# Three steps between the two layers of an expert tile, and transposes three steps ahead in two banks

## What was changed

The lag between the layers goes from two to three steps. The transposes run three steps ahead of the first layer, not two, and alternate between the bank of `rank` and a new bank, so that a transpose waits for the copy of two tiles before. VectorE weighs an output before it takes the next tile. TensorE gets a wait of its own for the silu that frees a bank of `h`. `TRAIL`, by which the scatters follow the gathers, goes from 7 to 9 with the lag.

```diff
@@ -1110,7 +1110,8 @@
 
 SLOTS = 3
 STEPS = 6
-LAG = 2
+LAG = 3
+AHEAD = 3
 TILES = (B * L * 2 + E * (P - 1)) // P
 TURNS = -(-TILES // STEPS)
 TRAIL = 2 * LAG + SLOTS
@@ -1188,7 +1189,7 @@
 
         rank = bank("rank")
         table = bank("table")
-        tp = rank
+        tp = [rank, bank("tp1")]
         hb = [bank(f"h{s}") for s in range(SLOTS)]
         yb = [table, bank("y1"), bank("y2")]
 
@@ -1416,7 +1417,7 @@
                 s = k % SLOTS
                 e = dve.value_load(texp_i[0:1, bass.ds(t, 1)], min_val=0, max_val=E - 1)
                 dve.wait_ge(tp_full, t + 1)
-                dve.tensor_copy(xt[s][:].rearrange("p a b -> p (a b)"), tp[:].bitcast(F16)[:, 0:4 * P])
+                dve.tensor_copy(xt[s][:].rearrange("p a b -> p (a b)"), tp[k % 2][:].bitcast(F16)[:, 0:4 * P])
                 if after:
                     dve.wait_ge(y_free, t - STEPS + 2)
                 dve.tensor_scalar(gate[k % STEPS][:], got[s][:].bitcast(F32)[:, bass.ds(e + D, 1)], MID_DOWN, None,
@@ -1434,8 +1435,8 @@
                                          op0=ALU.mult, op1=ALU.add).then_inc(y_free, 1)
 
 
-            take(0, 0, after=False)
-            take(1, 1, after=False)
+            for t in range(AHEAD):
+                take(t, t, after=False)
 
             done(dve.tensor_scalar(early[:], iota_t.rearrange("p (n s) -> p n s", s=SLOTS)[:, :, 0], first[:, E - 1:E], None,
                                    ALU.is_lt))
@@ -1443,20 +1444,20 @@
             dve.tensor_scalar(early_i[:], early_n[:], 16.0, 16.0, ALU.mult, ALU.max).then_inc(early_done, 1)
 
             for t in range(STEPS):
-                take(t + 2, t + 2, after=t + 2 >= STEPS)
                 if t >= LAG:
                     weigh(t - LAG, t - LAG, (t - LAG) // SLOTS, after=t - LAG >= SLOTS)
+                take(t + AHEAD, t + AHEAD, after=t + AHEAD >= STEPS)
                 hidden_low(t, t)
             with dve.Fori(1, TILES // STEPS) as i:
                 for s in range(STEPS):
                     t = i * STEPS + s
-                    take(t + 2, s + 2)
                     weigh(t - LAG, s + STEPS - LAG, i * (STEPS // SLOTS) + (s - LAG) // SLOTS)
+                    take(t + AHEAD, s + AHEAD)
                     hidden_low(t, s)
             for t in range(TILES // STEPS * STEPS, TILES + LAG):
-                if t + 2 < TILES:
-                    take(t + 2, t + 2)
                 weigh(t - LAG, t - LAG, (t - LAG) // SLOTS)
+                if t + AHEAD < TILES:
+                    take(t + AHEAD, t + AHEAD)
                 if t < TILES:
                     hidden_low(t, t)
 
@@ -1494,13 +1495,14 @@
                 ins = pe.matmul(table[:, 0:TILES], hot_r[:, j, :], pay[:, j, :], start=(q == 0), stop=(q == 2 * B - 1))
             ins.then_inc(table_full, 1)
 
-            def turn(t, k, n):
+            def turn(t, k, n, after=True):
 
                 s = k % SLOTS
                 pe.wait_ge(gathered[s], 16 * n)
-                pe.wait_ge(tp_free, t)
+                if after:
+                    pe.wait_ge(tp_free, t - 1)
                 g = got[s][:].bitcast(F16)
-                v = tp[:].bitcast(F16)
+                v = tp[k % 2][:].bitcast(F16)
                 for j in range(4):
                     ins = pe.transpose(v[:, j * P:(j + 1) * P], g[:, j * P:(j + 1) * P], identh[:])
                 ins.then_inc(tp_full, 1)
@@ -1526,11 +1528,13 @@
 
                 return [pe.snap(r, min_val=0, max_val=E - 1) for r in last]
 
-            def step(t, k, e, before, first=False):
+            def step(t, k, e, before, first=False, later=True):
 
                 s, q = k % SLOTS, (k - LAG) % SLOTS
                 if e is not None:
                     pe.wait_ge(tp_free, t + 1)
+                    if later:
+                        pe.wait_ge(silu_done, t - SLOTS + 1)
                 for m in range(MC):
                     j = 0
                     for c in range(KC) if e is not None else ():
@@ -1557,8 +1561,8 @@
                     pe.matmul(yb[q][:, 0:D], pick[:, bass.ds(before * P, P)], b2[:], start=False, stop=True,
                               skip_group_check=True).then_inc(y_full, 1)
 
-            turn(0, 0, 1)
-            turn(1, 1, 1)
+            for t in range(AHEAD):
+                turn(t, t, t // SLOTS + 1, after=t >= 2)
             pe.wait_ge(up_lo, 2)
             pe.wait_ge(split_in, 80)
             pe.wait_ge(packed_done, 1)
@@ -1569,10 +1573,11 @@
             for t in range(STEPS):
                 if t == LAG:
                     pe.wait_ge(b2_lo_in, 16)
-                step(t, t, own[t], own[t - LAG] if t >= LAG else None, first=t - LAG < SLOTS)
+                step(t, t, own[t], own[t - LAG] if t >= LAG else None, first=t - LAG < SLOTS,
+                     later=t >= SLOTS)
                 if t == LOAD_AT:
                     load(1, own)
-                turn(t + 2, t + 2, (t + 2) // SLOTS + 1)
+                turn(t + AHEAD, t + AHEAD, (t + AHEAD) // SLOTS + 1)
             with pe.Fori(1, TILES // STEPS) as i:
                 t = i * STEPS
                 before, own = earlier(), experts()
@@ -1580,13 +1585,13 @@
                     step(t + s, s, own[s], before[s] if s < LAG else own[s - LAG])
                     if s == LOAD_AT:
                         load(i + 1, own)
-                    turn(t + s + 2, s + 2, i * (STEPS // SLOTS) + (s + 2) // SLOTS + 1)
+                    turn(t + s + AHEAD, s + AHEAD, i * (STEPS // SLOTS) + (s + AHEAD) // SLOTS + 1)
             before, own = earlier(), experts()
             for s in range(TILES % STEPS + LAG):
                 t = TILES // STEPS * STEPS + s
                 step(t, t, own[s] if t < TILES else None, before[s] if s < LAG else own[s - LAG])
-                if t + 2 < TILES:
-                    turn(t + 2, t + 2, (t + 2) // SLOTS + 1)
+                if t + AHEAD < TILES:
+                    turn(t + AHEAD, t + AHEAD, (t + AHEAD) // SLOTS + 1)
 
 
 def extra_data(np, n, data):
```

## What the kernel has to compute

```python
x = x + attn(layernorm(x))                  # causal attention with rotation, x is (16, 128, 256)
x = x + xattn(layernorm(x), ctx, ctx)       # 8 heads, windows with dilation
t = layernorm(x).reshape(2048, 256)
logits = silu(t @ rw1 + rb1) @ rw2 + rb2    # 8 experts
w = softmax(top 2 of logits, the others -inf)
eh = silu(t @ ew1[e] + eb1[e])              # 256 -> 512, for each expert e
eo = eh @ ew2[e] + eb2[e]                   # 512 -> 256
x = x + t + sum over e of w[e] * eo
```

## Where the time went without the edit

| | before |
|---|---|
| median of 3 runs | 568.77 us |
| profiled execution | 567.42 us, span 565.6 us |
| TensorE busy, whole span | 476.6 us (84%) |
| VectorE, ScalarE, GpSimd busy | 367.2, 268.0, 162.0 us |
| 490 to 505 us: TensorE, VectorE, ScalarE, GpSimd busy | 13.46, 8.00, 6.90, 8.07 of 15 us |
| granted TensorE clock, 490 to 505 us | 1.00 |

### Profiler output for the unedited kernel

How to read it: one execution, slowest core, us unless ns; L and a number is a source line. 1 busy time by engine, 2 the same in 40 slices (tenths; PEclk the granted TensorE clock), 3 DMA queues, 4 the chain that set the end, 5 groups by cost and what they waited for, 6 DMA issues and landing times. The chain is left out here.

```text
span 565.6 us, 12080 instructions
## 1 busy us (share of the span) xinstructions
PE 476.6 (84%) x3828; PEld 333.6 (59%) x3829; DVE 367.2 (65%) x850; ACT 268.0 (47%) x695; POOL 162.0 (29%) x149
## 2 busy tenths in 40 slices
PE   1999889999989999989999989631698889988870
PEld 1555489655489655579655578530576666666640
DVE  5844786868676767676777467778255545455565
ACT  5355464365465265555266465113245544445530
POOL 0300341312132212042212032004355555555440
PEclk9999999999999999999999999875699999999995
DMA  8701000332300333300221275222322222222607
GB/s 332 288 0 39 1 1 4 110 124 100 112 0 0 111 96 126 112 0 0 74 81 67 76 298 198 101 73 101 115 68 62 66 68 72 73 70 61 205 22 297
DMA packets 21019, 53.84 MB, mean 95 GB/s; under 512 B 3325, under 2 KB 11662, under 8 KB 19840
## 3 DMA queue, kind: packets, MB, share of 16 engines
q1 hardware_dynamic: 16672, 41.91, 20.8%
q0 software_dynamic: 3744, 9.47, 5.6%
q10 hardware_dynamic: 576, 2.10, 0.9%
HBM read 36.63 MB, written 17.76 MB: 96 GB/s over the span
## 5 line engine op out<-in xcount | busy, mean ns | idle before, releaser
L854 PE MATMUL pj<-up,up_f 128*128 128x512 f16 x480 | 110.6, 383 | 6.3 <-ACT down L340 2.9
L1298 ACT ACTIVATE hT<-h,b 128x128 f32<-128x128 f32 x156 | 44.5, 367 | 86.6 <-remote 56.8
L854 PEld LDWEIGHTS pj<-up,up_f 128*128 128x128 f16 x480 | 45.6, 99 | 63.6 <-ACT down L340 6.8
L1539 PE MATMUL h<-xt,up 128*128 128x128 f16 x936 | 79.5, 223 | 0.8 <-issue 0.8
L1539 PEld LDWEIGHTS h<-xt,up 128*128 x936 | 65.4, 100 | 17.7 <-issue 2.8
L447 ACT ACTIVATE p<-sc,nm 128x128 f32<-128x128 f32 x128 | 45.3, 374 | 43.5 <-DVE nm L765 43.5
L293 POOL TENSOR_TENSOR pn<-p,inv 128x512 f32<-128x512 f32 x32 | 36.4, 1136 | 87.6 <-DVE inv L734 87.6
L1419 DVE COPY xt<-rank 128x512 f16<-128x512 f16 x39 | 16.5, 424 | 64.1 <-remote 47.8
L1252 POOL DMA_INDIRECT got<-rows,src_row x39 | 40.1, 1027 | 52.6 <-DVE gate L1422 39.9
L1262 POOL DMA_INDIRECT picked<-ys,dst_row x39 | 39.5, 1014 | 30.7 <-DVE gate L1422 12.5
L264 POOL TENSOR_TENSOR rstd<-veps,nhalf 128x4 f32<-128x4 f32 (+1 forms) x13 | 12.6, 971 | 117.4 <-DVE veps L508 117.1
(11 more groups left out here) (239 smaller groups left out, 952.9 us busy)
## 6 DMA issues: line engine op xcount, KB each, us to landing
raw<-in_staged SPq DMA_DIRECT2D x12, 512.0 KB, 5.4
split<-halves SPq DMA_DIRECT2D x12, 512.0 KB, 3.0
down<-split SPq DMA_DIRECT2D x4, 1024.0 KB, 7.9
up_f<-picked SPq DMA_DIRECT2D x6, 512.0 KB, 7.0
rows<-row SPq DMA_DIRECT2D x4, 528.0 KB, 3.0
xg<-in_x SPq DMA_DIRECT2D x4, 512.0 KB, 3.5
up<-in_ctx SPq DMA_DIRECT2D x4, 512.0 KB, 4.9
v<-in_w SPq DMA_DIRECT2D x2, 1024.0 KB, 9.3
```

Source lines behind the costliest of these rows:

```text
L854: last = pe.matmul(out, w(c), v(c), start=(i == 0), stop=(i == len(terms) - 1))
L1298: last = act.activation(hT[s][:, m, :], hb[s][:, m * P:(m + 1) * P], ACT.Silu, bias=b1[:, bass.ds(e * MC + m, 1)], scale=DOWN)
L1539: ins = pe.matmul(hb[s][:, m * P:(m + 1) * P], up_rows[:, bass.ds(at, P)], xt[s][:, x, :], start=(j == 0), stop=(j == 3 * KC - 1))
```

## A guess before measuring

The prediction took TensorE to set the pace in the expert stage. From 568.8 us it took 12.8 us of TensorE's stands and added 1.3 us for one more gather and its transposes: near 557 us, between 548 and 568 us.

## On the chip

The edit cost 1.2% of the run time.

The kernel after takes 576.48 us against 569.27 us (medians of six runs each): a ratio of 1.0123, with a 95% interval of 1.0107 to 1.0139. It is slower by about 7 us. The profiled execution has a span of 574.2 us against 565.6.

A forecast was written before the change was run, and what follows sets the result against it.

The forecast's parts named there:

- The second layer's wait for the low part: Expert stage, TensorE: stands for low part of hidden rows, ten times, 7.0 us in 75 us; three-step lag removes them.
- the 10 to 14 us of that wait: Expert stage: TensorE's stands for the low part, removed over 39 tiles; 12.8 us taken off the time.
- two estimates: TensorE's stands: 7.0 us over 26 tiles gives 10.5 over 39; 7.0 in 75 us gives 13.6 over 146 us.
- ScalarE's idle time: Before a tile, ScalarE idles up to 4.0 us, ten times in the stretch, release unnamed; extra step swallows it as lateness.
- The free step of 3.37 us: Expert stage, TensorE: step running freely, first layer's first product to next step's, 3.37 us; the step behind takes 4.28 us.
- Weighing ahead of the copy: On VectorE: weighing before the copy, with transposes one step further ahead in two banks, keeps the copy off the path.
- One gather more and its transposes ahead of the first step: Before the first expert step: added cost about 1.3 us, 1.0 us on GpSimd and some issue.
- The way to the other side: Expert stage: ScalarE and VectorE set the pace; TensorE's stand changes name, longer start and end cost 2 us; 571 us; slower 0.14.

## Afterwards

### Why the prediction was wrong

Side by side: the measured medians, and from the trace of each kernel two readings (a tile: from the end of the first layer of the tenth tile to that of the 34th, over 24; return: from VectorE's start after a long idle time to the start of GpSimd's next indirect DMA, a gather or a scatter, median of the rounds). The last two kernels have SyncE write the outputs in plain order and leave the sorting out:

| kernel | us | the kernel before beside it | a tile, us | return, us |
|---|---|---|---|---|
| before | 569.27 | | 3.82 | 1.26 |
| after | 576.48 | 569.27 | 4.07 | 2.60 |
| before, weighing first | 574.78 | 564.66 | 4.14 | 2.60 |
| lag 3 alone | 568.01 | 564.66 | 3.82 | 1.26 |
| transposes three ahead alone | 573.14 | 564.66 | 4.00 | 2.79 |
| after, take first again | 563.89 | 564.68 | 3.62 | 1.26 |
| before, scatters off GpSimd | 555.18 | 564.66 | 3.34 | 1.26 |
| after, scatters off GpSimd | 558.37 | 564.68 | 3.40 | 2.59 |

**The main cause.** Having VectorE weigh the last output before it takes the next tile makes the kernel slower: 574.78 us against 564.66 with that order alone, and 563.89 us against 564.68 with the whole change but the old order (for which the gate had to be copied aside). In the expert stage GpSimd issues its gathers and scatters (1.02 us each) back to back, in the kernel before in runs of one and three, which make a round of two tiles. TensorE's semaphore updates that fall into a longer run arrive late, up to 3.0 us after the recorded end of the instruction; the transposes' update, for which VectorE waits, comes 0.7 to 1.1 us after the run has ended. VectorE then takes a tile, and 0.78 us behind the gate of that take GpSimd's next gather starts. The weighing, 0.48 + 0.48 us, and 0.33 us of issue were put ahead of the take, into that return. It grew from 1.26 to 2.60 us; GpSimd's DMAs closed up into runs of four; the updates came up to 4.0 us late, and TensorE itself stood until they came (10.2 us in about 100 us; before, no halt of it ended that way); and a tile took 4.07 us, not 3.82. Over 24 tiles that is 6.0 of the 8.6 us between the two spans. With the scatters taken off GpSimd no update was over 0.38 us late, and the new order, with a return of 2.59 us, cost next to nothing (3.40 against 3.34 us a tile).

**Point by point.**

- *The second layer's wait for the low part ends with a third step of lag.* Right: ten waits with 7.0 us in 75 us became none.
- *So the 10 to 14 us of that wait come off the time.* Here the sum failed. (It took 12.8 us off, near the upper of two estimates, 10.5 and 13.6 us, without saying why.) The wait was a symptom: it arose because ScalarE heard of the first layer 2 to 3 us late. With the lag alone the kernel took 568.01 us against 564.66 and 3.82 us a tile, as before. In the whole change the stand came back as halts of TensorE inside its products, and every second step grew from 4.21 to 4.75 us in the mean.
- *ScalarE's idle time is lateness that the extra step swallows.* The forecast took it for a delay that more distance can absorb. It is part of a loop through GpSimd, VectorE and TensorE, and a longer lag between the layers does not shorten that loop. Taking the scatters off GpSimd did: no unnamed wait was left (56.8 us before the silu in the kernel before), a tile fell to 3.34 us and the kernel to 555.18 us against 564.66. The free step of 3.37 us that the forecast aimed at was within reach, but by GpSimd's work and not by the lag.
- *Weighing ahead of the copy keeps the copy off the path.* Wrong, and the most costly step. The copy and the gate behind it are what frees GpSimd. That was in the page of before: GpSimd's idle time ahead of the gathers ends at VectorE's gate, 39.9 of 52.6 us. The forecast read that row for the price of a gather alone.
- *One gather more and its transposes ahead of the first step cost 1.3 us.* Not seen. Three gathers run ahead in the kernel before as well, and from the first gather's start to the first tile's end it is 11.98 us before and 11.69 after. The first tile did end 1.55 us later, but the first gather already began 1.84 us later, behind a stretch in which TensorE's granted clock was 0.57 and not 0.78; that the two numbers are close is chance.
- *The way to the other side, a pace of ScalarE and VectorE that no lag shortens, at 571 us.* It had the right side and half the reason, and was given a chance of 0.14. The pace is real, but it is GpSimd's round. The forecast gave as the new wait the conversion, which waits for its own step's second layer; in the trace after, waits ahead of the conversion come to 0.3 us in 75 us.

Whether the lag and the transposes gain anything is not shown. With the old order kept a tile took 3.62 us in one trace, against 3.82 in the one trace of the kernel before; but that trace is from where the kernel before took 569.27 us and not 564.68. Timed side by side the kernel stands at 0.9988 of the time before (0.9956 to 1.0019), which is no difference that can be told.

The slow pace goes with the length of a run, not with the scatters as such. With the transposes three ahead alone (573.14 us against 564.66) one trace has both: 3.40 us a tile while the DMAs go in runs of two, 4.28 us once they go in runs of four. What stays open is the way by which GpSimd's DMAs hold TensorE's updates back, and whether only the updates are late or the products' last writes too: the recorded ends are modelled, and the next products start on for about 2 us before TensorE halts. What turns runs of two into runs of four in the middle of a trace was not tested either.

### What to carry to other kernels

When the profile shows two engines released at the same moment by something unnamed, find out what releases them before a lag or a buffer is added: here it closed a loop, and only the parts of the loop set the pace. In an in-order queue, put first what frees the engine that closes the loop, and look at what its followers need first in *their* order; 1.0 us of work and 0.3 us of issue placed ahead of it cost 0.25 us on each tile though VectorE was busy only half of the time. The idle time before an engine that seems to have slack (GpSimd, busy for 28% of the span) and the row that ends it tell which instruction that is; check the row against the waits in the code, for an engine that has several waits in a row can be shown with the last of them. And look for two paces within one trace before you read its mean.

### What the runs showed of the hardware

TensorE's semaphore updates arrive 0.01 us after the recorded end, or, around runs of GpSimd's indirect DMAs, up to 4.0 us late and then in a bunch (0.05 us apart). In the steady rounds a run of four (5.0 us) went with 2.4 to 4.0 us for the first layer's update in the kernel after, a run of three (3.7 us) with 2.1 to 3.0 us before, one gather alone, with the scatters off GpSimd, with at most 0.38 us. TensorE's halts of 0.5 to 1.2 us in the kernel after end at most 0.12 us before a late update rises (12 of 14). VectorE's and ScalarE's updates have a median of 0.01 us and were not seen to be held.

The Trainium skill says in "Perfetto Trace Analysis", under "Tensor Engine Instruction (MATMUL, LD_WEIGHTS)", that the recorded end of a matmul is an estimate and that the semaphore is pushed when PSUM has acknowledged the writes. The prompt updates agree, 0.01 us after the recorded end; that the two may lie 4.0 us apart the section does not say, and the measurement decides.

A gather's data moves after its instruction has ended: before, one was recorded from 490.91 to 491.94 us, and its packets ran from 492.63 to 493.40 us. The same page of the Trainium skill, under "DMA Instruction — SWDGE (GPSIMD)", says that the recorded end is that of making the descriptors and not of moving the data; the trace agrees.
